# A Mamba and mixture-of-experts block: pieces one per step, convolution ended from PSUM, rounding and residual on ScalarE, last softplus sum on GpSimd

## What was changed

The pieces get new places, mostly one to a step. The convolution has two pieces of 512 positions instead of four of 256; ScalarE writes only the tanh to SBUF and adds the bias in place in PSUM, and VectorE takes the product `xc` from PSUM in two halves. The softplus rounding (add 1, subtract 1) goes from VectorE to ScalarE as two passes. The residual `x + xn` goes from GpSimd to ScalarE as four passes with a scale of 1 + 1/std. The final sum of `dt` goes from VectorE to GpSimd, straight behind the sum that it needs. The load of the next x is issued ahead of the first loads of the sequence's C and gate rows.

The diff, without declarations, the code ahead of the loop and changes that only follow from these:

```diff
...
@@ -43,7 +43,7 @@
     E, _, F = keys.shape
     T = L // P
     TOP = 4
-    CONVS = 2 * H
+    CONVS = H
     GATE_LAG, Y_LAG, MOE_LAG = 1, 2, 2
     C_STORE, G_STORE = 4, 5
     LOADS = 10
@@ -58,19 +58,19 @@
-    AT = {"yT": 5, "m": 22, "glu": 33, "fin": 34, "xT": 7, "logits": 18, "conv0": 11, "conv1": 11, "conv2": 12,
-          "conv3": 12, "xdbl": 25, "dt": 29, "z0": 41, "z1": 43, "gT": 26}
-
-    AT_ACT = {"moe": 5, "xn": 6, "exp": 32, "ln": 34}
-    AT_DVE = {"yz": 4, "glu": 35, "fin": 37, "stats": 1, "xT": 9, "gates": 20, "xc": 16, "bc": 28,
-              "round": 35, "z0": 42, "z1": 44, "dt": 41}
-    AT_POOL = {"norm": 1, "chosen": 23, "rest": 35, "sum": 36, "residual": 36}
+    AT = {"yT": 5, "m": 10, "glu": 31, "fin": 34, "xT": 7, "logits": 19, "conv0": 13, "conv1": 16, "xdbl": 22,
+          "dt": 25, "z0": 40, "z1": 43, "gT": 28}
+
+    AT_ACT = {"xn": 4, "moe": 5, "exp": 28, "round": 29, "ln": 34, "residual": 40}
+    AT_DVE = {"yz": 4, "glu": 33, "fin": 36, "stats": 1, "xT": 10, "gates": 22, "xc0": 16, "xc1": 19, "bc": 26,
+              "z0": 41, "z1": 46, "dt": 44}
+    AT_POOL = {"norm": 1, "chosen": 24, "rest": 32, "sum": 36}
     JOBS = {"yT": ["yT0", "yT1"], "m": ["m"], "glu": ["g1", "g0"], "fin": ["fin0", "fin1"], "xT": ["xnT", "xn2T"],
             "dt": ["dt0", "dt1"]}
     MISC = {i: [job for piece in AT if AT[piece] == i for job in JOBS.get(piece, [piece])] for i in range(3 * N)}
     BACK = {"yT0", "yT1", "m", "g1", "g0", "fin0", "fin1"}
-    FRONT = ["xnT", "xn2T", "conv0", "conv1", "conv2", "conv3", "xdbl", "logits", "dt0", "dt1", "z0", "z1", "gT"]
+    FRONT = ["xnT", "xn2T", "conv0", "conv1", "xdbl", "logits", "dt0", "dt1", "z0", "z1", "gT"]
     ORDER = [j for i in range(N) for j in MISC[3 * i] + [f"S{i}"] + MISC[3 * i + 1] + MISC[3 * i + 2]]
     FIRST = [j for j in ORDER if j not in BACK]
     LAST = [j for j in ORDER if j not in FRONT]
...
@@ -307,9 +307,15 @@
             def body(stage, s):
                 if stage == "first":
                     load_x(after(s))
-                elif stage == "body":
-                    sp.wait_ge(xres_ready, s.b)
-                    load_x(after(s))
+                else:
+                    if stage == "body":
+                        sp.wait_ge(xres_ready, s.b)
+                        load_x(after(s))
+                    sp.wait_ge(hc_ready, s.b * N - 2)
+                    load_c(s, 0)
+                    sp.wait_ge(g_stored, 16 * s.b + 16)
+                    sp.wait_ge(hg_ready, s.b * N - 2)
+                    load_g(s, 0)
                 for k in range(N // 2):
                     if k == C_STORE and stage != "last":
                         store_c(after(s))
@@ -318,22 +324,13 @@
                     if k == N // 2 - 1:
                         if stage != "first":
                             store_out(stage, s, before(s))
-                        if stage == "last":
-                            break
+                        break
                     if stage != "first" or k >= 1:
                         sp.wait_ge(hc_ready, s.b * N + 2 * k)
-                    if k < N // 2 - 1:
-                        load_c(s, k + 1)
-                    else:
-
-                        load_c(after(s), 0)
-                        sp.wait_ge(g_stored, 16 * s.b + 32)
+                    load_c(s, k + 1)
                     if stage != "first" or k >= 1:
                         sp.wait_ge(hg_ready, s.b * N + 2 * k)
-                    if k < N // 2 - 1:
-                        load_g(s, k + 1)
-                    else:
-                        load_g(after(s), 0)
+                    load_g(s, k + 1)
             walk(sp, body)
             store_out("epi", None, last_seq)
...
@@ -355,6 +352,8 @@
             def norm_scales(s):
                 pool.wait_ge(mv_ready, s.b + 1)
+                if s is not first_seq:
+                    pool.wait_ge(xres_ready, s.b)
                 nc.gpsimd.tensor_tensor(vtmp[:], mv[:, :, 1], eps[:], ALU.add)
                 nc.gpsimd.tensor_tensor(shift[:], mv[:, :, 0], minus_one[:], ALU.mult)
                 nc.gpsimd.drain()
@@ -362,6 +361,7 @@
                 nc.gpsimd.drain()
                 nc.gpsimd.tensor_tensor(shift[:], shift[:], rstd[:, 0], ALU.mult).then_inc(shift_ready, 1)
                 nc.gpsimd.tensor_tensor(vtmp[:], mv[:, :, 1], rstd[:, 0], ALU.mult)
+                nc.gpsimd.tensor_tensor(one_rstd[:], rstd[:, 0], ones[:, 0:T], ALU.add)
                 nc.gpsimd.drain()
                 nc.gpsimd.tensor_tensor(vtmp[:], vtmp[:], rstd[:, 0], ALU.mult)
                 nc.gpsimd.drain()
...
@@ -369,20 +369,17 @@
                 nc.gpsimd.drain()
                 nc.gpsimd.tensor_tensor(rstd[:, 1], vtmp[:], minus_half[:], ALU.pow).then_inc(rstd_ready, 1)
-            def residual(s):
-
-                pool.wait_ge(xn_ready, s.b + 1)
-                nc.gpsimd.tensor_tensor(xres[:, s.par], xt[:, s.par], xn[:], ALU.add).then_inc(xres_ready, 1)
-
             def softplus_rest(s):
                 pool.wait_ge(rounded_ready, s.b + 1)
-                nc.gpsimd.tensor_tensor(drest[:], dexp[:], drest[:], ALU.subtract).then_inc(rest_ready, 1)
+                nc.gpsimd.tensor_tensor(drest[:], dexp[:], drest[:], ALU.subtract)
             def softplus_sum(s):
                 pool.wait_ge(ln_ready, s.b + 1)
-                nc.gpsimd.tensor_tensor(dln[:], dln[:], drelu[:], ALU.add).then_inc(sum_ready, 1)
+                nc.gpsimd.tensor_tensor(dln[:], dln[:], drelu[:], ALU.add)
+                nc.gpsimd.drain()
+                nc.gpsimd.tensor_tensor(dt[:, s.par], dln[:], drest[:], ALU.add).then_inc(dt_ready, 1)
             def gate(stage, now, i, n, ago=0, reused=True):
...
@@ -470,6 +462,13 @@
                     last = nc.scalar.activation(xn2[:, j], xn[:, j], ACT.Copy, scale=rstd[:, 1, j:j + 1])
                 last.then_inc(xn_ready, 1)
+            def residual(s):
+
+                for j in range(T):
+                    last = nc.scalar.activation(xres[:, s.par, j], xt[:, s.par, j], ACT.Identity,
+                                                bias=shift[:, j:j + 1], scale=one_rstd[:, j:j + 1])
+                last.then_inc(xres_ready, 1)
+
             def front_xT(stage, now, s):
                 k = wait_filled(act, stage, now, "xnT")
                 to_sbuf(xnT[:, s.par, 0], ps[:, RING + k]).then_inc(xnT_hi, 1)
...
@@ -486,12 +485,10 @@
             def front_conv(stage, now, part):
-                hh, half = part // 2, slice(part % 2 * L // 2, (part % 2 + 1) * L // 2)
                 k = wait_filled(act, stage, now, f"conv{part}")
-                nc.scalar.activation(cpre[:, hh, half], ps[:, RING + k, 0:L // 2], ACT.Identity,
-                                     bias=cb_half[:, hh:hh + 1])
-                nc.scalar.activation(cth[:, hh, half], ps[:, RING + k, 0:L // 2], ACT.Tanh,
-                                     bias=cb_half[:, hh:hh + 1]).then_inc(emptied[k], 1)
+                nc.scalar.activation(cth[:, part], ps[:, RING + k], ACT.Tanh, bias=cb_half[:, part:part + 1])
+                nc.scalar.activation(ps[:, RING + k], ps[:, RING + k], ACT.Identity,
+                                     bias=cb_half[:, part:part + 1]).then_inc(conv_ready, 1)
             def front_z(stage, now, part):
                 k = wait_filled(act, stage, now, f"z{part}")
...
@@ -522,10 +519,16 @@
             def front_exp(s):
                 nc.scalar.drain()
-                nc.scalar.activation(dexp[:], dexp[:], ACT.Exp, scale=-1.0).then_inc(exp_ready, 1)
+                nc.scalar.activation(dexp[:], dexp[:], ACT.Exp, scale=-1.0)
+
+            def front_round(s):
+
+                nc.scalar.drain()
+                nc.scalar.activation(drest[:], dexp[:], ACT.Copy, bias=1.0)
+                nc.scalar.drain()
+                nc.scalar.activation(drest[:], drest[:], ACT.Copy, bias=-1.0).then_inc(rounded_ready, 1)
             def front_ln(s):
-                act.wait_ge(exp_ready, s.b + 1)
                 nc.scalar.activation(dln[:], dexp[:], ACT.Ln, bias=1.0).then_inc(ln_ready, 1)
...
@@ -625,6 +630,12 @@
                         front_dt(stage, s)
                     if at == AT_ACT["exp"]:
                         front_exp(after(s))
+                    if at == AT_ACT["residual"]:
+                        if stage != "first":
+                            wait_emptied(act, stage, s, "fin1")
+                        residual(after(s))
+                    if at == AT_ACT["round"]:
+                        front_round(after(s))
                     if at == AT_ACT["ln"]:
                         front_ln(after(s))
                     for part in range(2):
...
@@ -696,10 +707,12 @@
                                                    in_values=gates[:, j], imm_value=0.0)
                 last.then_inc(left_ready, 1)
-            def front_xc(stage, now, s):
-
-                wait_emptied(dve, stage, now, "conv3")
```

(45 more changed lines are left out.)

## The program it belongs to

```python
xn = layernorm(x)                                   # 16 x 512 x 128
# Mamba block, on xn
xp, z = split((layernorm(xn) * ln_g + ln_b) @ in_proj_w.T)     # 256 channels each
xc = silu(causal_conv4(xp) + conv_b)
dt, Bm, Cm = split(xc @ x_proj_w.T)                 # 8, 16, 16
dt = softplus(dt @ dt_proj_w.T + dt_proj_b)
h[t] = exp(dt[t] * A) * h[t-1] + (dt[t] * xc[t]) * Bm[t]      # 16 states a channel
y = (sum(h * Cm) + xc * D) * silu(z)
m = gelu(y @ out_proj_w.T)
g = m @ glu_w.T + glu_b
mamba = g[:, :128] * sigmoid(g[:, 128:]) + xn
# experts, on xn
gates = top4(sigmoid(xn @ expert_sel.T))
moe = sum over experts of gate * relu(xn @ keys) @ values
out = x + mamba + moe
```

## Where the time went without the edit

| | before |
|---|---|
| time, median of three runs | 1336.51 us (1332.68 to 1339.31) |
| time of the profiled execution | 1344.92 us |
| span of the profile | 1342.9 us |
| TensorE busy (weight loads beside it) | 1136.3 us, 85% (795.3 us, 59%) |
| VectorE busy | 1182.3 us, 88% |
| ScalarE busy | 859.7 us, 64% |
| GpSimd busy | 1102.9 us, 82% |
| mean granted TensorE clock | 0.939 |
| chain that ended last, by engine | VectorE 47%, TensorE 17%, issue 16%, VectorE's queue 8%, ScalarE 6%, DMA 3%, GpSimd 2% |
| the same, by line | scan L856 26%, products L847 7% and L850 6%, `dt` to `dtu` L730 5% |

### One profiled run, no edit

How to read it: one execution, slowest core, us unless ns; L and a number is a source line. 1 busy time by engine, 2 the same in 40 slices (tenths; PEclk the granted TensorE clock), 3 DMA queues, 4 the chain that set the end, 5 groups by cost and what they waited for, 6 DMA issues and landing times.

```text
span 1342.9 us, 19074 instructions
## 1 busy us (share of the span) xinstructions
PE 1136.3 (85%) x5715; PEld 795.3 (59%) x5715; DVE 1182.3 (88%) x1100; ACT 859.7 (64%) x1436; POOL 1102.9 (82%) x713
## 2 busy tenths in 40 slices
PE   6496988979889798898969889797897979889887
PEld 4364755657566575756647566564755657566554
DVE  5498898998989889898998989989898998989994
ACT  4555675757667566675757767566675757767563
POOL 1579897888988979788887988989888888988895
PEclk9698998989999898998999999899998989999899
DMA  4333343432433324334433343334334343343341
GB/s 97 94 98 117 103 115 103 129 110 94 127 110 112 116 88 127 97 110 124 126 111 94 104 127 116 96 107 130 96 110 125 111 124 96 104 125 113 109 142 47
DMA packets 78297, 147.20 MB, mean 110 GB/s; under 512 B 9466, under 2 KB 27842, under 8 KB 78274
## 3 DMA queue, kind: packets, MB, share of 16 engines
q1 hardware_dynamic: 78274, 146.92, 36.7%
HBM read 141.12 MB, written 5.77 MB: 109 GB/s over the span
## 4 chain that ended last, share of the span: by engine, by line
DVE 47%; PE 17%; issue 16%; DVEq 8%; ACT 6%; DMA 3%; POOL 2%; SPq 1%; ACTq 0%; POOLq 0%
DVE h L856 26%; DVE ps L847 7%; DVE ps L850 6%; DVEq L730 5%; PE ps L871 5%; PE ps L884 3%; DMA xt<-in_L_attn_x_dram 3%; DVE rest_then_yz L723 3%; PE ps L1003 2%; PE ps L929 2%; PE ps L1012 2%; POOL hg L395 1%; DVEq L688 1%; DVE dtu L731 1%; ACT xn L470 1%
## 5 line engine op out<-in xcount | busy, mean ns | idle before, releaser
L448 POOL TENSOR_TENSOR hC<-h,Cs 128x1024 f32<-128x1024 f32 x256 | 608.6, 2377 | 153.4 <-DVE h L856 128.3
L856 DVE TENSOR_TENSOR_SCAN h<-dA,ps 128x1024 f32<-128x1024 f32 x256 | 584.6, 2284 | 24.7 <-issue 0.2
L595 ACT ACTIVATE dA<-dt,a_neg 128x511 f32<-128x511 f32 x512 | 340.4, 715 | 84.1 <-DVE h L856 83.7
L395 POOL TENSOR_TENSOR hg<-relu_s,Gs 128x512 f32<-128x512 f32 x256 | 353.5, 1381 | 9.2 <-PE ps L1003 6.6
L1003 PE MATMUL ps<-hg,val_sb 128*128 128x512 f32 x512 | 285.7, 642 | 21.2 <-POOL hg L395 21.2
L871 PE MATMUL ps<-ident,hC 128*128 128x128 f32 x2062 | 285.2, 284 | 14.0 <-POOL hC L448 7.1
L871 PEld LDWEIGHTS ps<-ident,hC 128*128 128x128 f32 x2062 | 251.0, 146 | 61.1 <-issue 29.5
L884 PE MATMUL ps<-xnT,key_t 128*128 128x512 f32 x768 | 258.8, 448 | 7.1 <-DVE outb L752 7.1
L1012 PE MATMUL ps<-bc,pick_b 96*128 96x512 f32 x256 | 155.4, 607 | 101.4 <-DVE h L856 101.2
L647 ACT ACTIVATE relu_s<-ps 128x512 f32<-128x512 f32 x256 | 152.0, 594 | 130.8 <-PE ps L884 129.6
L1012 PEld LDWEIGHTS ps<-bc,pick_b 96*128 96x128 f32 x256 | 49.9, 195 | 221.6 <-DVE h L856 191.6
(11 more groups left out here) (111 smaller groups left out, 1218.1 us busy)
## 6 DMA issues: line engine op xcount, KB each, us to landing
Cs<-c_rows SPq DMA_DIRECT2D x128, 512.0 KB, 3.9
Gs<-g_rows SPq DMA_DIRECT2D x256, 256.0 KB, 4.1
xt<-in_L_attn_x_dram SPq DMA_DIRECT2D x16, 256.0 KB, 4.2
out_dram<-outb SPq DMA_DIRECT2D x16, 256.0 KB, 3.8
g_rows<-gT SPq DMA_DIRECT2D x16, 64.0 KB, 5.0
c_rows<-rows SPq DMA_DIRECT2D x16, 32.0 KB, 1.6
hC<-in_L_attn_in_proj_w_dram SPq DMA_DIRECT2D x1, 256.0 KB, 3.0
hC<-n_L_attn_out_proj_w_dram SPq DMA_DIRECT2D x1, 128.0 KB
```

The source lines that it names most:

```text
L395: nc.gpsimd.tensor_tensor(hg[:, i % 2], relu_s[:, i % 4], Gs[:, i // 2 % 2, i % 2], ALU.mult).then_inc(hg_ready, 1)
L448: nc.gpsimd.tensor_tensor(hC[:, i % 4], h[:, i % 2], c_row, ALU.mult).then_inc(hc_ready, 1)
L595: last = nc.scalar.activation(dA[:, i % 2, hh, 1:L], dt[:, s.par, hh, 1:L], ACT.Exp, scale=a_neg[:, hh, i:i + 1])
L856: nc.vector.tensor_tensor_scan(h[:, i % 2].rearrange("p h t -> p (h t)"), dA[:, i % 2].rearrange("p h t -> p (h t)"), ps[:, low:low + 2].r ...
```

## A guess before measuring

The prediction took VectorE, busy 88% of the span, to bound the loop. From 1336 us it took 98 for VectorE's lost work, added 30 for GpSimd's bursts and took 15 for shorter waits: 1253 us, range 1215 to 1295.

## Measured

Run time went up by 4.8%.

The changed kernel took 1403.1 us (median of four runs, 1396.62 to 1406.15) against 1337.91 us before (the three runs above and one more): 1.0485 times the time, 95% interval 1.0432 to 1.0538, so 4.9% slower. The profiled execution took 1405.02 us, with a span of 1403.3 us.

What follows compares the result with a forecast made beforehand.

Steps and rivals of the forecast that it cites:

- the credit of 15 us for the new places: VectorE's waits for ScalarE and for x, 32.6 and 11.2 us in all, should shorten: 15 us credited.
- the 98 us of VectorE's work: In 16 sequences VectorE loses the dt sum, the rounding and part of the convolution's last product: 6.1 us each, about 98 us.
- the engine that sets the pace: VectorE, busy 88% of the span, taken to bound the loop, so that about 98 us saved there would count.
- GpSimd as the next limit, for 30 us: GpSimd, some 1125 us busy, becomes busiest; its bursts hold up scans through the two buffers of h: 30 us charged.
- The way to slower that was named: ScalarE's longer block, then GpSimd's three passes, delay dt; VectorE waits 6 to 8 us per sequence start: near 1345 us; slower 0.06.

## Review

### Why the prediction was wrong

The forecast was 1253 us, 6% faster; the kernel came out 4.9% slower, at 1403.1 us. Two terms of the forecast's sum (1336 - 98 + 30 - 15) failed: the credit of 15 us for the new places, one of which cost 88 us, and the 98 us of VectorE's work, counted in full.

- **The main cause** of the loss is one place in VectorE's table. The small piece `bc` (0.68 us), which frees the PSUM bank of the x projection, was put behind the scan of its step instead of ahead of it, while the `dt` matmuls, the next to want that bank, were put into TensorE's queue ahead of that scan's end. TensorE idled 2.3 us a sequence for it (36.3 us in all); behind the wait the granted clock fell, to a mean of 0.50 to 0.60 over the next 8.36 us in fourteen of fifteen sequences (the `dt` matmul took 1056 ns in the median, 587 before); and the spread of B, exp, the rounding and the gate product all came late. With this one piece back ahead of the scan and all else as changed, the kernel took 1315.2 us instead of 1403.1: 88 us, against a loss of 65. In the old kernel the same swap alone cost 45 us (1386.34 us). No run takes the wait and the clock apart; with the piece back, the same matmuls kept TensorE busy for 64.6 us less and it idled 24.7 us less.
- **The step of the prediction that failed, for the main part,** is the term for the new places: a credit of 15 us, because two waits of VectorE would shrink. They did (32.6 to 3.1 us for the normalised x, 11.2 to 8.7 us for the load), but one of the places cost 88 us on TensorE, whose queue and PSUM banks have no term in the sum at all. What was not done was to follow the two PSUM banks through the new order and ask, for each piece of TensorE, who frees its bank and where that stands. The convolution shows a smaller case: ended from PSUM, it made VectorE wait 45.0 us for ScalarE's passes, 0.3 us before.
- **That VectorE would lose 98 us of work** was right: 96.3 us (1182.3 to 1086.0). The step behind it failed too: that this work "lies on the engine that sets the pace" and so comes off the time in full. In the changed kernel VectorE's idle time grew by 156.7 us. With the one place put right VectorE was still busy 93.2 us less than before (1089.1 us), but the span was only 28.9 us shorter (1314.0 against 1342.9): the other 64.3 us came back as waits. With the rounding and the `dt` sum moved alone, in the old places, VectorE had 76 us less to do and the kernel was 2.0% slower: GpSimd's passes in a row held the experts' gate product and with it TensorE's queue, and VectorE's wait for z grew from 6.6 to 87.5 us.
- **GpSimd as the next limit, for 30 us,** did not come: GpSimd was busier than VectorE, as forecast, but with 1107.2 us (1102.9 before), not 1125, and the scans waited 0.4 us in all for `hC`, its product with C, which frees the buffers of `h`.
- **The way to slower that was named**, ScalarE's block of exp, rounding and log delaying the next sequence's `dt`, was not it either: VectorE waited 1.7 us in all for `dt`. With the two rounding passes put behind the gate passes the kernel still took 1392.14 us, and with the gate product, the largest wait of VectorE (112.3 us), put behind a scan 1391.55 us. Its wait was where the delay came out, not where it was made.
- **What the change is worth** without the one place: 1.9% less time than before (2.1% with the gate product moved too). The rest of the 6% forecast, some 60 us, was not found. With `bc` back alone, steps 5, 10 and 14 are still 7.4 us a sequence longer than before the change, and VectorE's longest waits are those for the gate product (54.6 us, 9.0 with it moved too), `xc` (some 44 us) and z (26 to 38 us); no run took these apart, so their cause stays open.

The Trainium skill, in "TensorE: Matmul & The Clock Gate" under "A second HAM failure mode: psum-queue depth-cycling", tells of a bf16 kernel in which short idle times of TensorE between groups, as it goes through PSUM banks, let its clock fall to half and climb again. This trace agrees as far as it goes: in the sequence shown the granted clock was 0.59 behind the wait for the bank, and 1.00 in the same place with the wait taken away.

### What to carry to other kernels

When pieces of work are given new places, follow every buffer that is used in turn: for each taker, find who frees it and what long instruction stands ahead of the freeing one in its engine's order. A short piece that frees a bank belongs ahead of a long instruction, not behind it; here that order was worth 88 us in one kernel and 45 us in the other. And the largest wait in a list can be the last link: take it away in an experiment, and if the time stays, look upstream for an engine that stands still on a small dependence.

### What the hardware showed that was not expected

More stood behind a wait of 2.4 us on TensorE than in it. In the changed kernel TensorE waited 36.3 us in all for the small piece that frees its bank; with that piece ahead of VectorE's scan, this wait was 0.8 us and the same 5331 matmuls kept TensorE busy for 64.6 us less (1099.0 against 1163.6 us).

The length of the wait alone does not tell what stands behind it. In the changed kernel TensorE idled 2.31 us ahead of the second gate matmul in two sequences that follow one another: over the next 5.80 us the mean granted clock was 1.00 in the first and 0.71 in the second, and the two matmul passes behind the wait took 1.13 and 1.80 us. In the old kernel with the freeing piece put behind the scan, ten waits of 2.0 us ahead of the experts' scores were followed by 5.80 us at a mean of 0.54 to 0.71 in eight sequences and at 1.00 in two. What decides between the two was not isolated by a run.
